# Two row tiles' product by Strassen's scheme in an adjacency layer

### Which function is being tuned?

```python
Wh = jnp.matmul(h, W)                         # W is 1024 x 1024, float32
Wh = Wh.reshape(B, N, H, F).transpose(0, 2, 1, 3)
Wh1 = jnp.matmul(Wh, a[:, :, :F, :])
Wh2 = jnp.matmul(Wh, a[:, :, F:, :])
e = leaky_relu(Wh1 + Wh2, 0.2)                # one number a row and head
att = jnp.where((adj == 0)[:, None, :, :], NEG_INF, e)
att = jax.nn.softmax(att, axis=-1) * adj[:, None, :, :]
h_prime = jnp.matmul(att, Wh)                 # then back to B, N, H * F
out = _layernorm(x + jax.nn.elu(h_prime))
```

### What was edited?

Two row tiles are taken together as a 2 x 2 block matrix (two tiles by two halves of K), and W as one of 2 x 2 blocks (halves of K by halves of its columns). The product is formed in seven steps of four blocks of K each, with three matmuls a block: 84 matmuls for two tiles, 168 a batch, where there were 192. Five of the seven steps have operands that are sums; Winograd's form of the scheme is used.

W's seven operands are formed once, at the start, and stay in high and low parts. x's operands are formed by VectorE (four sums of 512 columns for two tiles), rounded by ScalarE into a ring of four slots, and the low part is subtracted by GpSimd. Before, VectorE did that subtraction in tiles of 1024 columns. Three of the seven results are copied out of PSUM by ScalarE (`keep`), and three sums with later results are formed by VectorE (`finish_C`). Others accumulate in place in PSUM. The x of the residual is no longer added by VectorE from a tile: a DMA issued by GpSimd adds it to the tile of exponentials in SBUF, and the -1 of the ELU is left off, which the layer norm takes out. The transposed adjacency's high and low parts, the raw W, the last batch's ELU tiles and others share memory. The second product has its 64 matmuls still, in the other order of halves. The hardware loop is gone: all 32 batches are unrolled.

```diff
-        W_high = sb("W_high", [P, K, D], F32R)
-        W_low = sb("W_low", [P, K, D], F32R)
...
+        W_high = sb("W_high", [P, STEPS, KH, BANK], F32R)
+        W_low = sb("W_low", [P, STEPS, KH, BANK], F32R)
+
...
+        xa = [sb(f"xa{i}", [P, KH, P]) for i in range(4)]
+        xq = [sb(f"xq{i}", [P, KH, P]) for i in range(2)]
...
+        mass, denom, att_scale = expo, e_act, row_max
+
+        Y = [psum(f"Y{i}", [P, BANK]) for i in range(2)]
...
+        OPERAND = [xa[0], xq[0], xq[1], xq[0], xa[2], xa[1], xa[3]]
+        OPERAND_SUM = {1: 1, 2: 2, 3: 3, 4: 4}
+        OPERAND_LOAD = {0: 0, 5: 1, 6: 3}
+
+        BLOCKS = [(0, 1, 3), (1, 1, 4), (0, 0, 5), (1, 0, 6)]
+
+        def adj_at_step(b, i):
+            return ({3: (0,), 4: (1,), 5: (2,), 6: (3,)} if b == 0 else {1: (2,), 3: (3,)}).get(i, ())
+
...
-            def product(t, k, h):
-
-                high, low = xT_high[:, t % 2, k, :], xT_low[:, t % 2, k, :]
-                cols = slice(h * BANK, (h + 1) * BANK)
-                bank = Wh_ps[2 * (t % 2) + h]
-                nc.tensor.matmul(bank[:], high, W_high[:, k, cols], start=(k == 0), stop=False)
-                nc.tensor.matmul(bank[:], high, W_low[:, k, cols], start=False, stop=False)
-                return nc.tensor.matmul(bank[:], low, W_high[:, k, cols], start=False, stop=(k == K - 1))
-
...
+            def product(m, s):
+                g = STEPS * m + s
+                bank = (Y, Z, Y, Z, Y, X, Y)[s][m % 2]
+                slot = g % SLOTS
+                if s == 0 and m >= 2:
+                    pe.wait_ge(head_sum_ready, 3 * (m - 2) + 3)
+                if s in (2, 3, 4):
+                    pe.wait_ge(copied, 3 * m + s - 1)
+                if s == 6:
+                    pe.wait_ge(C_ready, 3 * m + 2)
+                pe.wait_ge(x_low_ready, g + 1)
+                for k in range(KH):
+                    if m == 0:
+                        pe.wait_ge(W_low_ready, 1 + k // 2 if s == 0 else s + 2)
+                    high, low = x_high[:, slot, k, :], x_low[:, slot, k, :]
+                    opens = s in (0, 1, 5)
+                    nc.tensor.matmul(bank[:], high, W_high[:, s, k, :], start=(opens and k == 0), stop=False,
+                                     skip_group_check=not opens)
+                    nc.tensor.matmul(bank[:], high, W_low[:, s, k, :], start=False, stop=False,
+                                     skip_group_check=not opens)
+                    done = nc.tensor.matmul(bank[:], low, W_high[:, s, k, :], start=False, stop=(k == KH - 1),
+                                            skip_group_check=not opens)
+                done.then_inc(step_done, 1)
+
...
-            def first_product():
-
-
-                pe.wait_ge(xT_low_ready, 1)
-                for k in range(K):
-                    pe.wait_ge(W_low_ready, k + 1)
-                    for h in range(HALVES):
-                        done = product(0, k, h)
-                        if k == K - 1:
-                            done.then_inc(Wh_done, 1)
-
-            def batch(b, first, last):
-
-                for t in range(T):
-                    n = T * b + t
-                    if first and t == 0:
-                        first_product()
-                        continue
-                    pe.wait_ge(xT_low_ready, n + 1)
-                    for h in range(HALVES):
-                        if not first or t >= 2:
-                            pe.wait_ge(Wh_a_ready, 2 * n + h - 3)
-                        for k in range(K):
-                            if t == T - 1 and h == 1 and k == K - 1:
-                                pe.wait_ge(wide_count_ready, b + 1)
-                            done = product(t, k, h)
-                        done.then_inc(Wh_done, 1)
-
+            for b in range(B):
+                for i in range(2 * STEPS):
+                    if i == 2 * STEPS - 1:
+                        pe.wait_ge(wide_count_ready, b + 1)
+                    product(2 * b + i // STEPS, i % STEPS)
                 wide = pe.value_load(wide_count[0:1, 0:1], min_val=0, max_val=N)
                 with pe.If(wide > 0):
...
+            def split_x(g):
+                m, s = g // STEPS, g % STEPS
+                if m >= PAIRS:
+                    return
+                if s in OPERAND_SUM:
+                    act.wait_ge(xq_ready, 4 * m + OPERAND_SUM[s])
+                else:
+                    act.wait_ge(xa_loaded[OPERAND_LOAD[s]][m % 2], 16 * (m // 2 + 1))
+                if g >= SLOTS:
+                    act.wait_ge(step_done, g - SLOTS + 1)
+                nc.scalar.activation(x_high[:, g % SLOTS], OPERAND[s][:], ACT.Copy).then_inc(x_high_ready, 1)
+
+            def keep(m, i):
+
+                act.wait_ge(step_done, STEPS * m + i + 1)
+                if m > 0:
+                    act.wait_ge(head_sum_ready, 3 * (m - 1) + (2 if i == 1 else 1))
+                target = (c_even[:, 0:BANK], c_odd[:], c_even[:, BANK:D])[i]
+                nc.scalar.activation(target, (Y, Z, Y)[i][m % 2][:], ACT.Copy).then_inc(copied, 1)
+
+            def split_Wh(m, e):
+                odd, h, s = BLOCKS[e]
+                b, t = m // 2, 2 * (m % 2) + odd
+                target = Wh_high[:, t, h * BANK:(h + 1) * BANK]
+                if e == 0:
+                    if b > 0:
+                        act.wait_ge(hp_done, 8 * b)
+                        act.wait_ge(sq_ready, T * (b - 1) + (3 if m % 2 else 0))
+                    if b == 0:
+                        act.wait_ge(W_low_ready, 8 if m else 6)
+                if e < 3:
+                    act.wait_ge(C_ready, 3 * m + e + 1)
+                    source = (c_even[:, BANK:D], c_odd[:], c_even[:, 0:BANK])[e]
+                    nc.scalar.activation(target, source, ACT.Copy).then_inc(Wh_high_ready, 1)
+                else:
+                    act.wait_ge(step_done, STEPS * m + s + 1)
+                    nc.scalar.activation(target, Y[m % 2][:], ACT.Copy, scale=-1.0).then_inc(Wh_high_ready, 1)
+
...
+            for b in range(B):
+                n = T * (b - 1)
+                for i in range(2 * STEPS):
+                    m, s = 2 * b + i // STEPS, i % STEPS
+                    if s in (1, 2, 3):
+                        keep(m, s - 1)
+                    if i > 0:
+                        split_x(STEPS * 2 * b + i + 3)
+                    if b == 0 and i < 4:
+                        split_W(3 + i)
+                    if s in (4, 5, 6):
+                        split_Wh(m, s - 4)
+                    if i == STEPS:
+                        split_Wh(m - 1, 3)
+                    if b > 0:
+                        if i == 0:
+                            below_zero(n + 1)
+                            exp_z(n + 1)
+                        elif i == 1:
+                            square(n)
+                        elif i == 2:
+                            below_zero(n + 2)
+                        elif i == 3:
+                            exp_z(n + 2)
+                        elif i == 4:
+                            square(n + 1)
+                            normalise(n)
+                        elif i == 5:
+                            below_zero(n + 3)
+                        elif i == 6:
+                            exp_z(n + 3)
+                        elif i == 7:
+                            square(n + 2)
+                        elif i == 8:
+                            normalise(n + 1)
+                        elif i == 9:
+                            normalise(n + 2)
+                        elif i == 10:
+                            square(n + 3)
+                        elif i == 12:
+                            normalise(n + 3)
+                    for t in adj_at_step(b, i):
+                        square_adj(b, t)
+                    if i in (5, 6, 8, 9):
+                        round_adjT(b, (5, 6, 8, 9).index(i))
+                    if i == 10:
+                        softmax_exp(b, 0)
+                split_x(STEPS * 2 * (b + 1) + 3)
+                split_Wh(2 * b + 1, 3)
...
-            def split_x(n, t):
-                dve.wait_ge(xT_high_ready, n + 1)
-                nc.vector.tensor_tensor(xT_low[:, t % 2, :, :], xT_tile[:, t % 2, :, :],
-                                        xT_high[:, t % 2, :, :].bitcast(F32),
-                                        ALU.subtract).then_inc(xT_low_ready, 1)
-
-            def add_x(m, b, t, place=exp_place):
-
-                dve.wait_ge(exp_ready, m + 1)
-                dve.wait_ge(x_loaded[t], 16 * (b + 1))
-                nc.vector.scalar_tensor_tensor(place[t], place[t], -1.0, x_tile[:, t, :],
-                                               ALU.add, ALU.add).then_inc(residual_ready, 1)
-
...
+            def sum_x(m, i):
+
+                if m >= PAIRS:
+                    return
+                if i == 0:
+                    if m > 0:
+                        dve.wait_ge(x_low_ready, STEPS * (m - 1) + 4)
```

(172 more changed lines are left out.)

586 lines of the change are left out of this document (286 added, 300 removed).

### What did one profiled run look like?

How to read it: one execution, slowest core, us unless ns; L and a number is a source line. 1 busy time by engine, 2 the same in 40 slices (tenths; PEclk the granted TensorE clock), 3 DMA queues, 4 the chain that set the end, 5 groups by cost and what they waited for, 6 DMA issues and landing times.

```text
span 1888.6 us, 28011 instructions
## 1 busy us (share of the span) xinstructions
PE 1861.6 (99%) x8192; PEld 1540.3 (82%) x8192; DVE 1405.1 (74%) x2729; ACT 1006.8 (53%) x1481; POOL 285.8 (15%) x1033
## 2 busy tenths in 40 slices
PE   8999999999999999999999999999999999999996
PEld 6887888888888888888888888888888888888885
DVE  6677777777777777777777777777777777777776
ACT  4445555555555565555555555555556555555556
POOL 1111111111111111111111111111111111111112
PEclk9999999999999999999999999999999999999998
DMA  8234444345444444444444434443444444444422
GB/s 306 102 135 140 155 150 133 133 140 166 149 134 133 152 155 155 132 136 148 139 155 150 133 133 146 167 144 135 132 155 149 155 146 132 139 139 155 150 95 101
DMA packets 98085, 274.01 MB, mean 145 GB/s; under 512 B 14992, under 2 KB 14992, under 8 KB 97936
## 3 DMA queue, kind: packets, MB, share of 16 engines
q1 hardware_dynamic: 98064, 273.74, 43.8%
HBM read 206.57 MB, written 67.11 MB: 145 GB/s over the span
## 4 chain that ended last, share of the span: by engine, by line
PE 97%; DVE 1%; DMA 1%; ACT 1%; POOL 0%; issue 0%; SPq 0%; POOLq 0%; DVEq 0%
PE Wh_ps L234 24%; PE Wh_ps L236 24%; PE Wh_ps L235 24%; PE hp_ps L252 12%; PE hp_ps L254 12%; DMA z<-in_W 1%; DVE W_low L494 0%; POOL rstd L604 0%; POOL var_eps L602 0%; ACT z L314 0%; DVE xT_low L398 0%; ACT W_high L331 0%; DVE Wh_low L422 0%; DVE Wh_a L429 0%; DVE z L412 0%
## 5 line engine op out<-in xcount | busy, mean ns | idle before, releaser
L234 PE MATMUL Wh_ps<-W_high,xT_high 128*128 128x512 f32 x2048 | 797.8, 390 | 8.9 <-DVE xT_low L398 8.8
L236 PE MATMUL Wh_ps<-W_high,xT_low 128*128 128x512 f32 x2048 | 797.4, 389 | 0.0
L235 PE MATMUL Wh_ps<-W_low,xT_high 128*128 128x512 f32 x2048 | 797.4, 389 | 0.0
L234 PEld LDWEIGHTS Wh_ps<-W_high,xT_high 128*128 128x128 f32 x2048 | 385.0, 188 | 89.1 <-DVE xT_low L398 8.8
L235 PEld LDWEIGHTS Wh_ps<-W_low,xT_high 128*128 128x128 f32 x2048 | 385.1, 188 | 79.9
L236 PEld LDWEIGHTS Wh_ps<-W_high,xT_low 128*128 128x128 f32 x2048 | 384.9, 188 | 79.9
L252 PE MATMUL hp_ps<-Wh_high,adjT 128*128 128x512 f32 x1024 | 399.5, 390 | 1.9 <-DVE Wh_low L422 1.9
L254 PE MATMUL hp_ps<-Wh_low,adjT 128*128 128x512 f32 x1024 | 399.3, 390 | 0.0
L422 DVE TENSOR_TENSOR Wh_low<-Wh_ps,Wh_high 128x512 fp32r<-128x512 f32 x256 | 175.8, 687 | 279.3 <-ACT Wh_high L358 279.2
L486 DVE TENSOR_TENSOR z<-hp_ps,att_scale 128x512 f32<-128x512 f32 x256 | 177.0, 692 | 156.8 <-PE hp_ps L254 149.0
L320 ACT ACTIVATE elu_neg<-z,minus_mean 128x1024 f32<-128x1024 f32 x126 | 144.9, 1150 | 264.0 <-DVE minus_mean L416 264.0
(11 more groups left out here) (60 smaller groups left out, 1196.1 us busy)
## 6 DMA issues: line engine op xcount, KB each, us to landing
xT_tile<-in_xT SPq DMA_DIRECT2D x128, 512.0 KB, 5.1
x_tile<-in_x SPq DMA_DIRECT2D x128, 512.0 KB, 3.3
out<-z SPq DMA_DIRECT2D x128, 512.0 KB, 4.2
adjT_tile<-in_adjT SPq DMA_DIRECT2D x128, 256.0 KB, 3.8
adj_tile<-in_adj SPq DMA_DIRECT2D x128, 256.0 KB, 3.0
z<-in_W SPq DMA_DIRECT2D x8, 512.0 KB, 5.4
elu_neg<-in_a SPq DMA_DIRECT2D x1, 1024.0 KB, 8.3
wide_line<-wide_rows SPq DMA_DIRECT2D x32, 0.5 KB, 2.5
```

What stands on the lines that cost most here:

```text
L234: nc.tensor.matmul(bank[:], high, W_high[:, k, cols], start=(k == 0), stop=False)
L235: nc.tensor.matmul(bank[:], high, W_low[:, k, cols], start=False, stop=False)
L236: return nc.tensor.matmul(bank[:], low, W_high[:, k, cols], start=False, stop=(k == K - 1))
```

### What were the times without the change?

| Quantity | Value |
|---|---|
| Median of 3 runs | 1888.49 us |
| Profiled execution's own time | 1890.36 us |
| Its span | 1888.6 us |
| Granted TensorE clock, mean | 0.996 of full speed |
| TensorE matmuls | 1861.6 us busy (99%), 8192 |
| VectorE | 1405.1 us (74%) |
| ScalarE | 1006.8 us (53%) |
| GpSimd | 285.8 us (15%) |
| DMA | 274.01 MB, mean 145 GB/s |

### What happened to the run time?

New time over old: 1.329, so slower.

The kernel with the seven steps takes 2510.65 us (median of 4 runs, 2508.97 to 2513.95) where the kernel before took 1888.7 us in the same runs: a ratio of 1.329 (95% interval 1.327 to 1.332), 622 us slower.

A forecast was written before the change was run, and what follows sets the result against it. TensorE was taken to set the time: 1888.5 us less 174.5 of removed matmuls gave 1714; with 20 us of small waits, 10 at the start and 5 at the end, it predicted 1749 us, range 1716 to 1822.

The forecast's parts named there:

- 24 of 256 matmuls a batch: All batches: 768 matmuls removed at 0.227 us each, 174.5 us, all of it on the path.
- ScalarE's busy time in a batch: Each batch: from 31.2 us to about 39 us, with six added copies and fourteen roundings in place of four larger ones.
- VectorE's was forecast at about 43: Each batch: loses 9.7 us of work and gains 9.1, so about 43 us busy of 52.7.
- The way in which it would end on the other side: Seven steps lock to the ScalarE, GpSimd and VectorE chain: over 5.5 us waits a batch, about 1905 us; slower had 0.09.
- both are some 95% full in the product phase: Product phase, 38.2 us of a batch: VectorE and ScalarE nearly full there, though neither is the limit on average.
- small waits of TensorE, 0 to 2 us a batch, 20 us in all: Seven steps: waits expected from fixed engine order, x held three steps (8 us) ahead, and bank copies due within 2.7 us.
- GpSimd's price: Each batch: fourteen low parts at twice VectorE's 0.62 us, 17 us beside GpSimd's existing 8.75, which fits.
- The ends: Start: seven operands of W formed before the first pair is done, 10 us; end: last rows wait for adding DMA, 5.
- 1714 us: Whole kernel with no new wait: 1888.5 less 174.5 us of removed matmuls, 52.7 us a batch.

### Why was the prediction wrong?

**The main cause.** Strassen's scheme puts sums and copies between the matmuls, and ScalarE and VectorE, each working in a fixed order, hand them back and forth. In the steps in which results are finished, VectorE needs 4.5 to 5.8 us from one operand of x to the next, where TensorE's step takes 2.72. TensorE runs out of operands and banks twice a batch: it idles 614 us of 2507 (27 before), and some 206 us more go because the clock it is granted is low after each stop. Without any row finishing the kernel still took 2312 us; with ScalarE's rounding of Wh moved ahead of x's and GpSimd's subtraction cut to 4 columns as well, it took 1950. These two edits, both in the exchange, were worth 362 us there. In the full kernel the first alone gave 161 us and the second alone 103.

**What was right.** The prediction took 24 of 256 matmuls a batch at 0.227 us as the gain, 174.5 us. That much work is gone: 7424 matmuls at this distance are 1687 us. ScalarE's busy time in a batch was forecast well, about 39 us against 38.0 measured. VectorE's was forecast at about 43 and measured at 48.8; 4.0 us of that are its meeting with GpSimd, since with GpSimd's subtraction cut to 4 columns VectorE is busy 129 us less in the span. The way in which it would end on the other side, a lock of the steps to the chain of ScalarE, GpSimd and VectorE, is what happened; but it was priced at 5.5 us of waits a batch, 1905 us in all, and TensorE idles 19.2 us a batch, with the clock's 6.4 on top.

**The step that failed.** From "both are some 95% full in the product phase" it expected "small waits of TensorE, 0 to 2 us a batch, 20 us in all". TensorE idles 587 us more than before. In one batch of 78.9 us it was busy for 59.0 and stood for 19.9. The sum had compared busy times, and what set the pace was the time from one result to the next through two engines. Of the 4.6 us between two sums of x only 2.6 are VectorE's own work on four instructions of 0.6 to 0.7 us; 1.2 us are the wait for ScalarE's rounding of Wh, which stands behind its rounding of x, and 0.7 us the meeting with GpSimd. The next interval, of 5.8 us, has both too, and 4.0 us of VectorE's own work: a mean over the batch hid that this step is longer than TensorE's even without any wait. With the two roundings changed in order, and nothing else, the kernel took 2349 us: 161 less.

**GpSimd's price.** The prediction put fourteen low parts at 17 us a batch, which fits. They take 1.3 us each, so 18 us, and as busy time that was right. What was left out is what they do to VectorE: an instruction of VectorE with two SBUF inputs that begins during GpSimd's subtraction takes up to 1.37 us for 0.69 in the batch read. With GpSimd's subtraction cut to 4 columns the kernel took 2408 us, 103 less. When only the order was changed, the delay went to the neighbouring multiplication (0.69 to 1.44 us) and did not vanish. The Trainium skill (SBUF — State Buffer, "SBUF: two separate sides") says that GpSimd and a VectorE instruction with two SBUF inputs share a port pair as an exclusive lock, held for the whole instruction by whichever starts first. The trace agrees in the main: VectorE's instruction began 0.48 us into GpSimd's and ended 0.56 us after it, a little less than its full 0.69. The Trainium skill's add of 2048 columns at 4497 ns (GPSIMD Engine Reference, "Performance versus the Vector engine") gives an estimate of 1.1 us for 512 columns; the trace shows 1.3, and it decides.

**The clock.** No term stood for it. In the kernel before, TensorE did not stop within the 58 us read, and the granted clock there was 1.00. Here it is 0.59 to 0.61, mostly the lower level of 1.2 GHz, for about 5 to 7 us after each stop, and matmuls follow at up to 0.43 us in place of 0.227. That is 6.3 us in the batch read, more than the 5.5 us that the matmuls save. It also takes back part of what a split stop saves: with two squares put behind the copies TensorE idled 84 us less, in more and shorter stops, and was busy 54 us longer for the same matmuls.

**The adding DMA.** It lands 5.5 to 6.6 us after its issue, where the plain load took 3.3, and VectorE waits 138 us for it in all. The prediction charged it only at the end of the kernel. Without it (and without x) the kernel took 2450 us, 60 less: real, and a small part.

**The ends.** The prediction put 10 us on the start and 5 on the end. The first batch's second product starts at 87.6 us, where it was 54.9 before with 5.5 us more of matmuls in front of it: 38 us more. In that stretch TensorE idles 36 us (9 before), and 13 us of its busy time are the lower clock's (2 before). From the last matmul to the end it is 25 us, 16 before: 9 us, where 5 were put.

**The sum.** 1714 us, and 31 times 24.0 us (a batch takes 76.7 us from one second product to the next, averaged over the kernel, and 52.7 were forecast), 38 at the start and 9 at the end make 2505 us of the 2511 measured. The four edits together (order of roundings, later squares, no adding DMA, 4 columns for GpSimd) gave 2010 us, 501 less, though alone they gave 161, 32, 60 and 103. That fits one chain, and a shorter wait gives its clock back too: matmuls at the lower clock cost 109 us there, not 206. Even then it is slower than before, with 212 us of idle time of TensorE. Ahead of the second product it still waits 3.8 us a batch, for the last low part of Wh and the first scaled rows; no run tried to order that away.

### What carries over to other kernels?

A change that takes matmuls away and puts small steps between them must be costed as a chain: for each step, add up the time from one handoff to the next through all engines in their fixed order, and compare that with TensorE's step, not busy time with busy time. Where two results wait for one engine, run first the one that another engine stands still for. Before a load is moved to GpSimd, look at which instructions of VectorE with two SBUF inputs will run beside it.

And count for each stop of TensorE the matmuls at the lower clock that follow it: two short stops paid for them twice here.

### What did the runs show of the hardware?

- A subtraction of 128x512 float32 takes GpSimd 1.3 us and VectorE 0.69. Beside it, a VectorE instruction with two SBUF inputs took up to 1.44 us on the mean of its group, and 0.69 in the same group with GpSimd cut to 4 columns or out of its way.
- After a stop of 11.2 us the granted clock was 0.59 over 4.6 us, and then 1.00. After the stops around the start of the second product (8.5 us idle of 13.7) it was 0.61 over 6.8 us. With the first stop split in two, it was 0.50 for 4.8 and 5.0 us behind the two parts.
- A DMA of 512 KB that adds into SBUF landed in 5.5 to 6.6 us (median, by destination) and held GpSimd for 0.95 us at its issue; the plain load of the same data landed in 3.3.
